# Group 0's q/k rows behind the first four tiles' tokens, and the first head's scores at tiles 7 to 11

## The chip, the cores and the metric

The kernel runs on one core of a Trainium2 chip. The metric is the device time of one execution in microseconds (us): 456.98 us as the median of three runs of the kernel before (456.95 to 459.09). Smaller is better.

## What is computed

The kernel is one transformer layer on 2 sequences of 1024 tokens of width 256, 2048 tokens in all. The same normalised tokens go through an attention with 16 heads of width 16 and an ALiBi bias, and through a mixture of 16 experts with 2 per token and one shared expert; both results are added to the input.

```python
x = L0_attn_hidden_states
xn = _layernorm(x, axis=-1)
x = x + _L0_attn_ref(xn, ...) + _L0_ffn_ref(xn, ...)
```

Inside the attention the scores are `q k / sqrt(16) + slope * (key - query)`, masked above the diagonal, then a softmax over the keys. The kernel takes the maximum of every row of scores first, and subtracts it inside the later score product. Inside the experts each chosen expert computes `silu(g) * u @ down`, weighted by the router.

## The kernel before, in words

**Stages.** First the tokens are normalised, the weights are split, and q, k and v are made for all tokens; the q and k parts are stored to a DRAM tensor, `qk_parts`. The router then gives every token two slots among 6144 sorted slots, and GpSimd (POOL) scatters the tokens there, with 32 indirect DMAs from L589, to the DRAM tensor `sorted_tokens`. The shared expert runs on TensorE (PE) beside that. Then comes the **tile loop**: 48 tiles (NT) of 128 sorted tokens, 12 (NTH) for each of the four heads of group 0. Last comes the attention over 8 groups (NG) of 4 heads.

**The tile loop.** The token tiles come through four buffers, `x_in`. SyncE's queue (SP) loads tiles 0 to 3 at once (L479) when the last scatter has landed (L470). Each later load, `next_tile` (L490), waits until PE has transposed the tile that held its buffer; so tile 7's load is issued when step 0 has transposed tile 3. PE first transposes tiles 0 and 1, makes gate and up products for both, and transposes tile 2 (L1286 to L1296). Then `tile_step` (L1247) is repeated: transpose the hidden values of tile k, transpose the tokens of tile k+3 (`tokens_in`, L1230), make the gate and up products of tile k+2 (L1242), and the down product of tile k (L1258). ScalarE (ACT) copies the transposes out of PSUM and makes the tanh; VectorE (DVE) copies the tile's output (L1022) and makes the hidden values (L1012, L1015). SP stores that output (`store_tile`, L475), and behind each of the first 24 stores it loads one piece of the q/k rows of groups 1 to 3 (L500).

**Group 0 beside the tiles.** The four heads of group 0 need the maxima of their scores before the attention starts. For head j, `first_scores` (L1261) is called after eight of the twelve tile steps, once for each query tile q; it multiplies 128 queries by (q+1)*128 keys into banks 6 and 7 of PSUM. DVE reduces that with `first_maxima` (L1026), which it reaches only after the output copy and the two hidden-value operations of the same step (L1037 to L1040). Each call but the first of all waits until the reduction of the call before is done, because all share the two banks:

```python
if first and n == 0:
    pe.wait_ge(s_first[0], LOADS * DMA)
if not (first and n == 0):
    pe.wait_ge(s_ff, n)
```

`FIRST_HEAD_AT` (L96) lists the tile at which the first head does query tile q; it was 4, 5, 6, 7, 8, 9, 10, 11. PE and DVE read the same list, and each runs every q whose entry is the current tile, in order.

**Group 0's rows.** The q and k rows of group 0 are 8 pieces (`load_piece`, L394), of 384, 256, 128 and 96 KB for q and 384, 256, 128 and 120 KB for k. POOL issues them (L606) after the scatter, the copies of v (L594), and waits for the shared expert's last product and for the stored parts (L602 to L605). Behind them POOL adds the output bias to the tokens (L613), and then waits for all tile outputs (L615) before its gathers (L623).

Of the kernel before, what the change touches and what calls it, by code (L numbers as in the profile page):

```python
# [25 lines left out]
NTH = NT // HG  # L26
SLOTS = NT * P
NG = B * H // HG
QT = S // P
# [63 lines left out]


FIRST_AT = [(q * NTH + NTH // 2) // QT for q in range(QT)]
FIRST_HEAD_AT = [NTH - QT + q for q in range(QT)]  # L96
LAST_HEAD_AT = list(range(QT))
FIRST_NEG_AT = QT + 1

# [48 lines left out]
def build(nc, x, qkv_w, qkv_b, out_w, out_b, slopes, gate_w, ebias, sg_w, su_w, sd_w, e_gu, e_dn,  # L148
          c_ident, c_perm, c_bf, c_pos, c_coef, c_last, c_row, y):
    ctx = ExitStack()  # L150
    with ctx:
# [3 lines left out]
        def sem(name):  # L155
            return ctx.enter_context(nc.semaphore(name))
# [161 lines left out]
        s_xin = [sem(f"tile_loaded{i}") for i in range(4)]  # L318
# [67 lines left out]
        DMA = 16  # L386
# [7 lines left out]
        def load_piece(queue, g, piece):  # L394

            side, t0, n = ROW_PIECES[piece]
            dst, order = (q_buf, k_buf)[side][g % NBUF], (Q_PARTS, K_PARTS)[side]
            done = (s_first, s_ld)[g // NBUF][g % NBUF]
            if n == 0:
                rows = (N_ALIBI, N_AUX)[side]  # L400
                queue.dma_start(dst[AUX0:AUX0 + rows, :, :],
                                auxd[side, g:g + 1, :, 0:rows, :].rearrange("g j r s -> r (g j) s")
                                ).then_inc(done, DMA)
                return
            if side == 0:
                p0 = order[t0]
                src = qkd[0, p0:p0 + 1, g:g + 1].rearrange("n g d j s -> (g d) n j s").broadcast_to([HD, n, HG, S])
            else:
                src = qkd[1, 0:n, g:g + 1].rearrange("n g d j s -> (g d) n j s")
            queue.dma_start(dst[HD * t0:HD * (t0 + n), :, :], src).then_inc(done, DMA)  # L410

        @block.sync
        def _(sp):
# [43 lines left out]
            for i in range(NQK):  # L457
                _, fc, tc = JOBS[QKJ[i]]
                side, g0 = fc // 2, tc // 2 * 4 + fc % 2 * 2
                cols = slice(tc % 2 * CH, (tc % 2 + 1) * CH)  # L460
                sp.wait_ge(s_res, i + 1)
                sp.dma_start(qkd[side, :, g0:g0 + 2, :, :, cols].rearrange("n g d j s -> (g d j) n s"),
                             parts[:, i % RING, :, :]).then_inc(s_parts[i % RING], DMA)
# [81 lines left out]
        def _(pool):  # L545
# [57 lines left out]
            pool.wait_ge(s_auxst, 4 * DMA)  # L603
            for i, stored in enumerate(s_parts):
                pool.wait_ge(stored, DMA * len(range(i, NQK, RING)))  # L605
            for piece in range(LOADS):  # L606
                load_piece(pool, 0, piece)

# [197 lines left out]
        def _(dve):  # L806
# [219 lines left out]
            def first_maxima(j, q, n):  # L1026

                dve.wait_ge(s_fr, n + 1)
                v.reduce_max(mx[:, 0, :].rearrange("p (j t) -> p j t", j=HG)[:, bass.ds(j, 1), q],
                             ps[:, 6 * CH:6 * CH + (q + 1) * P], axis=AX.X).then_inc(s_ff, 1)  # L1030

            def tile_steps(j, first, last):
                k = j * NTH
                for u in range(NTH):
# [3 lines left out]
                    for q in range(QT):  # L1038
                        if (FIRST_HEAD_AT if first else LAST_HEAD_AT if last else FIRST_AT)[q] == u:
                            first_maxima(j, q, j * QT + q)  # L1040
# [89 lines left out]
        def _(pe):  # L1130
# [130 lines left out]
            def first_scores(j, q, n, first):  # L1261
# [5 lines that stand above are left out]
                w = (q + 1) * P  # L1267
                qq = qs[0:K_MAX, 0, bass.ds(j, 1), q * P:(q + 1) * P].rearrange("p j s -> p (j s)")
                for c in range(0, w, CH):
                    e = min(w, c + CH)  # L1270
                    te.matmul(ps[:, 6 * CH + c:6 * CH + e], qq,  # L1271
                              ks[0:K_MAX, 0, bass.ds(j, 1), c:e].rearrange("p j s -> p (j s)"), start=True, stop=e < w)
                te.matmul(ps[:, 6 * CH + w - P:6 * CH + w], idb, mask_q, start=False, stop=True).then_inc(s_fr, 1)

            def tile_steps(j, first, last):
                k = j * NTH
                for u in range(NTH):
                    tile_step(k + u, u, NTH - u if last else NT, (j * (NTH // 4) + (u + 3) // 4 + 1) * DMA)
                    for q in range(QT):
                        if (FIRST_HEAD_AT if first else LAST_HEAD_AT if last else FIRST_AT)[q] == u:  # L1280
                            first_scores(j, q, j * QT + q, first)
# [145 lines left out]
```

## Time and profile before

| | us |
|---|---|
| median of three runs | 456.98 |
| the profiled execution, its own time | 456.31 |
| its span in the trace | 454.3 |

The span is the trace's time from the first to the last instruction, 2.0 us less than the execution's own time. Times of rows count from the span's start. PE is TensorE's matmul side and PEld its weight loads; a matmul's end is modelled, since matmuls are pipelined. "idle before <-" names what ended the idle time ahead of an instruction. The granted clock is 1.00 for 2.4 GHz and 0.50 for 1.2 GHz.

### The profile page before, as it was taken

What the parts mean: (1) busy time and instruction counts of PE and PEld (TensorE: products, weight loads), DVE (VectorE), ACT (ScalarE), POOL (GpSimd) and SP (SyncE); (2) the same over time, 40 slices, a digit from 0 to 9 for tenths busy, and PEclk for the clock granted to TensorE, in tenths of its full rate; (3) what the DMA queues carried; (4) which work ended last, traced back from release to release, by engine and by line L of the source; (5) the groups of instructions that cost most, each with busy time, mean ns of one, the idle gap of its engine ahead of it and who ended that gap; (6) DMA issues with size and microseconds to landing.
All of it is one profiled execution on the core that took longest, in us unless ns stands there. A gap on an engine that the chain in (4) does not pass through costs nothing.

```text
span 454.3 us, 8303 instructions
## 1 busy us (share of the span) xinstructions
PE 411.5 (91%) x2805; PEld 247.3 (54%) x2805; DVE 330.2 (73%) x891; ACT 241.2 (53%) x567; POOL 180.9 (40%) x200
## 2 busy tenths in 40 slices
PE   3589898844999999997999999999999999999995
PEld 3438787733767777774445354453545435435444
DVE  3778979460467666788987989789887998853356
ACT  1642465001433334333776868678676787766740
POOL 2291477776000000001888888888500103910000
PEclk9799999885999999999999999999999999999999
DMA  8888999995799994424218448183460310001212
GB/s 267 198 347 303 341 375 329 305 256 104 164 253 231 245 227 139 124 94 145 62 49 146 95 89 159 48 159 48 75 94 3 83 20 5 0 7 49 93 36 82
DMA packets 50490, 66.41 MB, mean 146 GB/s; under 512 B 12433, under 2 KB 43285, under 8 KB 48883
## 3 DMA queue, kind: packets, MB, share of 16 engines
q1 hardware_dynamic: 45667, 55.18, 45.3%
q0 software_dynamic: 3680, 10.31, 9.1%
q8 instruction: 23, 0.38, 0.4%
q10 hardware_dynamic: 1104, 0.41, 0.4%
q14 instruction: 16, 0.13, 0.1%
HBM read 39.30 MB, written 27.25 MB: 146 GB/s over the span
## 4 chain that ended last, share of the span: by engine, by line
PE 69%; DVE 10%; POOL 7%; DMA 7%; issue 3%; ACT 3%; SPq 0%; POOLq 0%; DVEq 0%
PE ps L1347 15%; PE ps L1331 14%; PE ps L1317 12%; PE ps L1242 10%; POOL sorted_tokens L589 7%; PE ps L1258 5%; DMA x_in<-sorted_tokens 4%; PE ps L1334 3%; PE ps L1369 2%; PE ps L1233 2%; DVE masked L1063 2%; PE ps L1271 2%; DMA x_sb<-x 2%; PE ps L1189 2%; ACT pt L782 1%
## 5 line engine op out<-in xcount | busy, mean ns | idle before, releaser
L782 ACT ACTIVATE pt<-ps 128x512 f32<-128x512 f32 (+3 forms) x384 | 159.1, 504 | 62.0 <-PE ps L1334 47.7
L1063 DVE CUSTOM_DVE_ANT_0 masked<-ps,above_row 128x384 bf16<-128x384 f32 (+3 forms) x168 | 85.5, 526 | 8.5 <-PE ps L1317 7.2
L1066 DVE TENSOR_REDUCE mx_lo<-ps 128x1 f32<-128x512 f32 x112 | 76.9, 686 | 13.9 <-PE ps L1317 13.9
L623 POOL DMA_INDIRECT yg<-sorted_outputs,slot_i x32 | 32.4, 1014 | 111.8 <-DMA sorted_outputs<-y_out 103.5
L1347 PE MATMUL ps<-pt,vg 128*32 128x512 f32 (+3 forms) x768 | 71.9, 492 | 0.0
L1331 PE MATMUL ps<-qk 111*128 111x512 bf16 (+3 forms) x192 | 58.3, 329 | 2.7 <-ACT pt L782 1.6
L1331 PE MATMUL ps<-qs,ks 111*128 111x512 bf16 (+3 forms) x192 | 59.9, 327 | 0.0
L1317 PE MATMUL ps<-qk 108*128 108x512 bf16 (+3 forms) x192 | 58.3, 327 | 0.2 <-DVE mx_lo L1066 0.2
L1242 PE MATMUL ps<-w_gu,hx 128*128 x192 | 53.1, 401 | 1.5 <-issue 1.2
L1334 PE MATMUL ps<-cbf 128*128 128x128 bf16 x256 | 53.8, 219 | 0.0
L1317 PE MATMUL ps<-ks,qs 108*128 108x512 bf16 (+3 forms) x144 | 43.7, 328 | 1.7 <-DVE y_out L1022 0.5
L755 ACT ACTIVATE hx<-ps 128x384 f32<-128x384 f32 (+1 forms) x48 | 22.9, 478 | 36.0 <-PE ps L1233 34.4
L589 POOL DMA_INDIRECT sorted_tokens<-xn,slot_i x32 | 32.0, 999 | 24.3 <-DVE slot_i L943 14.9
L1022 DVE COPY y_out<-ps 128x256 f32<-128x256 f32 x48 | 20.4, 424 | 28.5 <-PE ps L1258 28.4
L1347 PEld LDWEIGHTS ps<-pt,vg 128*32 128x32 f32 x768 | 20.0, 109 | 34.4 <-ACT pt L782 18.3
L1242 PEld LDWEIGHTS ps<-w_gu,hx 128*128 128x128 f32 x192 | 33.8, 195 | 7.8 <-issue 4.1
L1331 PEld LDWEIGHTS ps<-qk 111*128 111x128 bf16 x192 | 18.3, 97 | 24.5 <-ACT pt L782 13.3
L639 POOL TENSOR_SCALAR yg<-yg,gates 128x256 f32<-128x256 f32 x32 | 30.1, 941 | 3.0 <-DMA yg<-sorted_outputs,slot_i 1.8
L1258 PE MATMUL ps<-w_dn,hx 128*128 x96 | 30.3, 397 | 0.9 <-ACT hx L755 0.9
L1334 PEld LDWEIGHTS ps<-cbf 128*128 128x128 bf16 x256 | 25.1, 98 | 10.0
L1233 PE MATMUL ps<-ident,x_in 128*128 128x128 f32 x96 | 19.2, 283 | 11.5 <-DMA x_in<-sorted_tokens 11.5
L1317 PEld LDWEIGHTS ps<-qk 108*128 108x128 bf16 x192 | 18.3, 98 | 20.3 <-DVE mx L1063 6.5
(183 smaller groups left out, 690.4 us busy)
## 6 DMA issues: line engine op xcount, KB each, us to landing
sorted_tokens<-y_out SPq DMA_DIRECT2D x12, 512.0 KB, 4.9
qk_parts<-parts SPq DMA_DIRECT2D x16, 384.0 KB, 4.5
x_in<-sorted_tokens SPq DMA_DIRECT2D x48, 128.0 KB, 4.3
sorted_outputs<-y_out SPq DMA_DIRECT2D x48, 128.0 KB, 2.3
qk<-qk_parts SPq DMA_DIRECT2D x8, 384.0 KB
w_gu<-e_gu SPq DMA_DIRECT2D x1, 2816.0 KB, 13.6
x_sb<-x SPq DMA_DIRECT2D x4, 512.0 KB, 8.4
w_dn<-e_dn SPq DMA_DIRECT2D x1, 2048.0 KB, 7.8
```

What stands on the lines that cost most here:

```text
L589: g_.indirect_dma_start(out=xsd, out_offset=bass.IndirectOffsetOnAxis(ap=slot_i[:, k, t:t + 1], axis=0), in_=xn[:, t, :], in_offset=None). ...
L623: g_.indirect_dma_start(out=yg[:, n % 4, :], out_offset=None, in_=ysd, in_offset=bass.IndirectOffsetOnAxis(ap=slot_i[:, k, t:t + 1], axis= ...
L639: g_.tensor_scalar(yg[:, n % 4, :], yg[:, n % 4, :], gates[:, k, t:t + 1], None, ALU.mult).then_inc(s_gw, 1)
L782: sc.activation(pt[:, s % 4, j, lo:CH], bank(n % 3)[:, lo:CH], ACT.Exp).then_inc(s_exp, 1)
L1063: v.tensor_tensor_reduce(masked[:, n % 4, 0:w], src[:, 0, :], above_row[:, CH - w:], 1.0, NEG, ALU.add, ALU.max, dst).then_inc(s_mxf, 1)
L1066: v.reduce_max(dst, src, axis=AX.X).then_inc(s_mxf, 1)
L1242: ins = te.matmul(bank(2 + w, 2 * F), hx[:, 1 - w, 1 + c, :], w_gu[:, bass.ds(e, 1), c, :].rearrange("p o f -> p (o f)"), start=c == 0, st ...
L1258: te.matmul(bank(4 + w, D), hx[:, w, 0, :], w_dn[:, bass.ds(e, 1), :].rearrange("p o f -> p (o f)"), start=True, stop=True).then_inc(s_dn, 1)
L1317: ins = te.matmul(out[:, at:at + w], q_buf[g % NBUF][0:K_MAX, j, qt * P:(qt + 1) * P], k_buf[g % NBUF][0:K_MAX, j, c0:c1], start=True, sto ...
L1331: ins = te.matmul(out[:, lo:CH], k_buf[g % NBUF][0:K_EXP, j, kb * P:(kb + 1) * P], q_buf[g % NBUF][0:K_EXP, j, qc * CH + lo:(qc + 1) * CH] ...
L1334: ins = te.matmul(out[:, lo:lo + P], idb, mask_k, start=False, stop=True)
L1347: ins = te.matmul(ps[32 * j:32 * j + 32, OUT_BANK * CH + lo:(OUT_BANK + 1) * CH], vg[:, par, kb, j, :], pt[:, s % 4, j, lo:CH], start=kb = ...
```

## The change

POOL waits, before it issues the 8 pieces of group 0's rows, until the loads of tiles 0 to 3 have landed in `x_in`. The list of the first head's scores becomes 7, 8, 8, 9, 9, 10, 10, 11: query tile 0 at tile 7, tiles 1 and 2 at tile 8, 3 and 4 at tile 9, 5 and 6 at tile 10, and 7 at tile 11, as before.

```diff
-FIRST_HEAD_AT = [NTH - QT + q for q in range(QT)]
+FIRST_HEAD_AT = [NTH - (QT + 2 - q) // 2 for q in range(QT)]
...
             for i, stored in enumerate(s_parts):
                 pool.wait_ge(stored, DMA * len(range(i, NQK, RING)))
+            for loaded in s_xin:
+                pool.wait_ge(loaded, DMA)
             for piece in range(LOADS):
                 load_piece(pool, 0, piece)
```

## Rows read from the trace of the kernel before

**Rows 1.** The page: busy time of PE, share of the span, instructions
```profile
PE 411.5 (91%) x2805; PEld 247.3 (54%) x2805; DVE 330.2 (73%) x891; ACT 241.2 (53%) x567; POOL 180.9 (40%) x200
```

**Rows 2.** Chain of waits, 90 to 126 us: start us, us, what
```profile
91.36 4.85 DMA sorted_tokens<-xn,slot_i
...
96.61 11.36 DMA x_in<-sorted_tokens
...
108.01 0.69 PE ps L1233 x2
...
119.63 6.01 DMA x_in<-sorted_tokens
```

**Rows 3.** Line L473, the loads issued at 96.2, 105.1 and 108.7 us
```profile
L473 SPq DMA_DIRECT2D x_in<-sorted_tokens x1: 338/338/338, 96.2 to 96.2; - x1
DMA to landing us min/median/max: 8.0/8.0/8.0
...
L473 SPq DMA_DIRECT2D x_in<-sorted_tokens x1: 320/320/320, 105.1 to 105.1; - x1
...
DMA to landing us min/median/max: 3.5/3.5/3.5
...
L473 SPq DMA_DIRECT2D x_in<-sorted_tokens x1: 320/320/320, 108.7 to 108.7; - x1
...
DMA to landing us min/median/max: 2.0/2.0/2.0
```

**Rows 4.** Timeline of POOL, then DMA issues with KB and us to landing
```profile
93.43 1.64 POOL L410 DMA_DIRECT2D qs<-qk_parts  x3
...
97.14 0.62 POOL L401 DMA_DIRECT2D ks<-aux_rows  x1
...
ks<-aux_rows POOLq DMA_DIRECT2D x1, 120.0 KB, 10.7
```

**Rows 5.** Windows: start:end, us, busy (count) by engine, clock, DMA share, GB/s
```profile
100.00:102.00 2.00, 0.00 (x0) 0.00 (x0) 0.18 (x2) 0.00 (x0) 1.67 (x1) 0.50 0.99 159
...
116.00:120.00 4.00, 4.00 (x23) 3.16 (x22) 2.23 (x8) 1.68 (x6) 0.00 (x0) 1.00 0.55 131
120.00:124.00 4.00, 3.94 (x22) 3.09 (x22) 2.28 (x10) 1.92 (x5) 0.00 (x0) 1.00 1.01 238
124.00:128.00 4.00, 3.39 (x18) 2.42 (x17) 1.47 (x6) 1.07 (x4) 0.00 (x0) 1.00 1.15 237
```

**Rows 6.** Timeline of SP and of PE, from the first loads to step 4
```profile
96.22 18.54 SPq L473 DMA_DIRECT2D x_in<-sorted_tokens  x8
...
109.18 3.77 PE L1242 MATMUL ps<-w_gu,hx 128*128 x8 [0.48 <-issue]
...
113.86 0.33 PE L1250 MATMUL ps<-ident,hh 128*128 128x128 f32 x1 [0.47 <-ACT hx L745]
...
121.30 0.38 PE L1233 MATMUL ps<-ident,x_in 128*128 128x128 f32 x2
```

**Rows 7.** Timeline: the reductions of q 1, 3, 5, and PE's next step
```profile
125.12 0.28 PE L1250 MATMUL ps<-ident,hh 128*128 128x128 f32 x1
...
126.01 0.42 DVE L1029 TENSOR_REDUCE mx<-ps 128x1 f32<-128x256 f32 x1
...
130.03 0.28 PE L1250 MATMUL ps<-ident,hh 128*128 128x128 f32 x1
...
130.81 0.68 DVE L1029 TENSOR_REDUCE mx<-ps 128x1 f32<-128x512 f32 x1
...
134.14 0.28 PE L1250 MATMUL ps<-ident,hh 128*128 128x128 f32 x1
...
134.81 0.95 DVE L1029 TENSOR_REDUCE mx<-ps 128x1 f32<-128x768 f32 x1
```

**Rows 8.** Costliest groups, POOL: busy, mean ns, idle before and its end
```profile
L623 POOL DMA_INDIRECT yg<-sorted_outputs,slot_i x32 | 32.4, 1014 | 111.8 <-DMA sorted_outputs<-y_out 103.5
```

## The prediction

> **What bounds the kernel now.** I read the page first: PE is busy for 91% of the span [rows 1], so a gain has to come from a stretch in which PE waits. The chain of waits shows one such stretch that touches the change [rows 2]. The last scatter lands at 96.21 us (91.36 + 4.85), SP then issues the token loads, and PE does not transpose tile 1 before 108.01, when that tile's 128 KB have been under way for 11.36 us. The load's own line says how much of that is not the load: tile 0 took 8.0 us, while loads issued later took 3.5 and 2.0 us [rows 3]. Beside the slow ones lies POOL's traffic. POOL issues group 0's 8 pieces, 1752 KB, from 93.43 to 97.76, and the last lands 10.7 us after 97.14, at 107.8 [rows 4], just when tile 1 gets through. So the tokens that PE waits for share the DMA engines with rows that nobody needs before tile 4. The windows add two things [rows 5]: PE does nothing from 100 to 102 and its granted clock is at 0.50 there, and from 120 on the DMA share is at 1.0 (238 GB/s), because the pieces of groups 1 to 3, the tile loads and the stores go on together, while from 116 to 120 it is at 0.55. The DMA engines therefore have some idle time behind the present stall and little after 120. In the loop PE is busy for 4.00 of 4.00 us, and 3.94 of 4.00 in the next window: there its own instructions set the pace, at about 1.75 us a step without scores ((121.30 - 114.0) / 4 = 1.8, tile 3's transposes standing at about 114.0, just behind 113.86) [rows 6].
>
> **The change part by part.** *First tokens earlier.* Tiles 0 to 3 now go with no rows beside them. A single load alone took 2.0 us, one beside the last of the rows 3.5 [rows 3]; four come in a row, so I take 2.5. Tile 1, issued at about 96.6, is transposed at about 99.2 instead of 108.01: 8.8 us earlier (between 7.8 and 9.3). The last scatter may gain too, since its 4.85 us lie beside the first pieces [rows 2, 4]; no row shows a scatter alone. It gains nothing if the pieces did not hold it, and no more than 4.85 - 2.0 = 2.8 if it lands as fast as a load alone. I take nothing, and keep up to 1 us for the range, as other loads ran beside it as well.
>
> *The clock.* Behind the stall, the 8 gate and up products took 3.77 us [rows 6] at a half clock. At the full clock that is at most halved, to 1.9. Whether the clock falls in a pause of 2 to 3 us is not in the trace: it was at 0.50 after a pause of 4 us and more. So the gain lies between nothing and 1.9 us. I take nothing, since the next term covers it.
>
> *The rows now collide with later tokens.* Step 0 stood at 113.86 [rows 6] and moves to about 105.1 (8.8 earlier), or 103.2 with a full clock. POOL sees tile 3's tokens at about 100 (the loads are issued some 0.4 us apart, 96.22 and 96.6 for the first two [rows 2, 6], so the fourth at about 97.5, plus 2.5) and issues the pieces from there. From first issue to last landing they took 14.4 us before (93.43 to 107.8) [rows 4]; without the scatter and the four loads between them they may take 10. So they occupy the engines from about 101 to somewhere between 110 and 114.5, and I take 112.5. Tiles 4 and 5 are requested when tiles 0 and 1 are transposed, at 99 to 100, ahead of nearly all pieces. Tile 6 is requested at about 104 and tile 7 behind step 0: its load was issued at the end of the eight that run from 96.22 to 114.76, 0.9 us after step 0 began [rows 6], so now at about 106. These meet the rows, and a load beside rows took 8.0 to 11.4 us [rows 2, 3]. Tile 7 lands between 109.5 (3.5 us) and 117.4 (11.4); I take 113.0, just behind the rows, as tile 1 did. Step 4 needs it. Step 4's token transposes stood at 121.30 [rows 6] and come at 113.0: of the 8.8 us, 8.2 or 8.3 are left; I count 8.2. With no stall they would stand at 112.5, or 110.5 with a full clock.
>
> At this place a rule bears on the sum. The rows show loads slowed while rows are in flight, and fast when they are not. The Trainium skill (DMA: Bandwidth & Descriptors, section "Issuing engines are not separate DMA queues") states that DMAs started by any engine run on the same 16 DMA engines and interleave. By the rows taken alone the sum is the one below; by the rule taken to its end, the moved rows slow every load beside them until the backlog has drained, which is the second rival.
>
> *The first head's scores.* The products are the same, so PE's work moves from tiles 4 to 6 to tiles 8 to 10 at no cost. The new part is a wait. In tiles 8, 9 and 10 the second query tile can start only when DVE has reduced the first, and DVE gets to that only behind the output copy and the hidden values of that step. Behind the wait on PE stand the next step's transposes and products, and ACT and DVE wait for those. Rows of before tell when PE could have gone on and when the reduction ended [rows 7]. For q = 1 PE went on at 125.12 and the reduction ended at 126.43 (126.01 + 0.42): 1.31 us. For q = 3 it is 130.03 against 131.49: 1.46. For q = 5, 134.14 against 135.76: 1.62. Together 4.4 us, and about 0.05 for each hand-over: 4.5. The bounds are 0, if these steps wait for tokens anyway, and about 6, if PE also restarts its pipeline each time. I take 4.5. The second reduction of each pair is done before PE's next output is, as a step is 1.75 us and the longest takes about 1.1.
>
> *Edits at nothing.* The wait on POOL also holds back the bias addition (L613) by some 7 us; POOL sits idle for 103.5 us until the last outputs are stored [rows 8], which covers it. If that cover were gone it would cost those 7 us. SP's queue has the same instructions. The wait on group 0's rows, now ahead of tile 7's score at about 120, finds them landed at 112.5 or 114.5. The stall of about 0.6 us at the load of 6.01 us [rows 2] (3.39 of 4.00 us busy [rows 5]) I leave as it is.
>
> The sum is -8.2 + 4.5 = -3.7 us. What follows the tile loop waits for its last outputs and moves along whole. Against the profiled execution's 456.31 us it gives 452.6; the median of the runs is 0.67 higher, so 453.3 us.
>
> **The rivals.** *Nothing collides (faster still).* If tiles 6 and 7 come in time and the clock holds, step 4 stands at 110.5, 10.8 us earlier, and the wait at the load of 6.01 us goes too (0.6): -10.8 - 0.6 + 4.5 = -6.9, or 450.1. For it: tiles 4 and 5 are asked for before the rows, and the DMA engines are at 0.55 from 116 to 120 [rows 5]. Against it: the rows' 10 us must lie somewhere, and the present loads beside them took 8.0.
>
> *The backlog goes on into the loop (slower).* SP's loads of tiles 6 to 11 would share the engines with the rows, then with stores and group 1's pieces, which begin as soon as step 0 is done. At 11.4 us for tile 7, step 4 stands at 117.4: a gain of 3.9. If the next round of four loads takes 8.0 each in place of 6.0 [rows 2, 3], the loop waits 2.0 us more. With the pairs' 4.5 this is -3.9 + 2.0 + 4.5 = +2.6, or 459.6. It decides from where step 4 comes later than 116.8, since then less than 4.5 us is saved. For it: the DMA share of 1.0 after 120. Against it: an idle DMA of before now works, and PE's waits at tiles 8 to 10 give the loads time back, so that both prices are not paid in full. By the same rule of the skill, this is the interleaving carried through.
>
> *The change doesn't do what it says.* If the first loads are late for another reason than the rows, they land at 104 to 108 as now, the rows follow until about 122, and the pairs still cost 4.5, with some 2 us for tiles 6 and 7: 463.5. Against it: nothing else large is in flight there, and loads just after the rows took 2.0 us [rows 3].
>
> **How the numbers follow.** About 0.5%, or 2.3 us, is what a measurement of this kernel can tell from no change: under 454.7 is faster, over 459.3 slower. I give the forecast 0.54 (451 to 455.5 by its bounds; 0.46 of it faster), nothing collides 0.18, the backlog 0.23 (456 to 461, and 0.13 of it slower), and the last 0.05. That makes faster 0.64, same 0.18, slower 0.18. The range runs from 449.8, the first rival with a little of the scatter's gain, to 459.0, within the backlog's case; it leaves out some 0.05 below and 0.15 above.
>
> **What would show it.** In the profile of the changed kernel the four first loads should land in 2 to 3 us, tile 1 be transposed near 99, and step 4's tokens near 113, with a wait on a load at tile 6 or 7 ahead of it. PE should wait for DVE's reduction three times, 1.3 to 1.6 us each. The rows should land by 115. The forecast is wrong if step 4 comes after 116.8, if more than 1 us of waits on loads follows it, if the pairs cost far from 4.5, or if the time from the loop's end to the end of the span changes.

## The result, and the profile after

The changed kernel takes 458.19 us (median of 20 runs, 455.87 to 460.41), the kernel before 456.59 beside it (20 runs, 452.20 to 459.27). The ratio is 1.0049, with a 95% interval from 1.0028 to 1.0071: slower by 0.5%, some 2.2 us (1.3 to 3.2). The forecast was 453.3 us. The ratios, here and below, leave out runs more than 1.5% above the fastest of their kernel, such as two of these 20 before (the median without them is 456.13) and, below, one of 591.84 us among the six with the scores alone.

The chain of waits of the changed kernel between 92 and 115 us answers [rows 2] (start us, us, what).

```profile
92.03 4.75 DMA sorted_tokens<-xn,slot_i
...
97.19 2.18 DMA x_in<-sorted_tokens
99.41 0.45 PE ps L1235 x2
99.89 0.39 ACT hx L747
100.28 0.56 issue
100.84 3.78 PE ps L1244 x8
104.62 0.44 PE ps L1235 x2
105.07 9.38 DMA x_in<-sorted_tokens
114.49 0.44 PE ps L1235 x2
```

Three of its token loads, by their line, answer [rows 3].

```profile
L473 SPq DMA_DIRECT2D x_in<-sorted_tokens x1: 338/338/338, 96.8 to 96.8; - x1
DMA to landing us min/median/max: 2.0/2.0/2.0
...
L473 SPq DMA_DIRECT2D x_in<-sorted_tokens x1: 320/320/320, 105.1 to 105.1; - x1
DMA to landing us min/median/max: 9.4/9.4/9.4
...
L473 SPq DMA_DIRECT2D x_in<-sorted_tokens x1: 319/319/319, 106.4 to 106.4; - x1
DMA to landing us min/median/max: 8.2/8.2/8.2
```

The wait on POOL does what it says. Tile 0's load lands in 2.0 us in place of 8.0, and tile 1 is transposed at 99.41 in place of 108.01 [rows 2]. But the load of 11.36 us on the chain has a successor: tile 6's, asked for at 105.1, takes 9.4 us. PE does steps 0 to 2 meanwhile, and in step 3 it cannot transpose tile 6 before 114.49. Tile 7's load, asked for at 106.4, lands at 114.6. PE's timeline has the two pauses, before tile 0 and before tile 6:

```profile
98.91 0.94 PE L1235 MATMUL ps<-ident,x_in 128*128 128x128 f32 x4 [2.05 <-DMA x_in<-sorted_tokens]
...
114.49 0.44 PE L1235 MATMUL ps<-ident,x_in 128*128 128x128 f32 x2 [1.37 <-DMA x_in<-sorted_tokens]
```

POOL's timeline, against [rows 4], shows what lies beside the late loads: the rows are issued from 100.98 and the last lands at 104.69 + 9.5 = 114.2.

```profile
100.98 1.63 POOL L410 DMA_DIRECT2D qs<-qk_parts  x3 [6.82 <-DMA x_in<-sorted_tokens]
...
104.69 0.61 POOL L401 DMA_DIRECT2D ks<-aux_rows  x1
```

The DMA issues give KB and us to landing of that last one.

```profile
ks<-aux_rows POOLq DMA_DIRECT2D x1, 120.0 KB, 9.5
```

The windows (columns as in [rows 5]) show the same stretch from the engines' side.

```profile
100.00:104.00 4.00, 3.16 (x8) 2.55 (x9) 1.36 (x7) 0.55 (x2) 3.02 (x6) 0.50 0.71 168
104.00:108.00 4.00, 3.53 (x11) 2.42 (x10) 0.57 (x2) 1.15 (x3) 4.00 (x5) 0.50 1.01 164
...
112.00:116.00 4.00, 2.04 (x10) 1.21 (x9) 1.20 (x4) 0.95 (x3) 2.59 (x2) 1.00 1.05 208
```

From 104 to 108 the DMA share is at 1.0 while only 164 GB/s move, and PE is busy for 2.04 of 4.00 us from 112 to 116. The granted clock falls here too: it is 0.97 from 98 to 100 and 0.50 from 100 to 102, after PE had been busy for 0.86 of 2.00 us from 96 to 98 and for 0.85 from 98 to 100.

Last the pairs, in the timeline, against [rows 7]. PE's wait on the reduction of the first score stands in brackets on the line of the second score of each pair.

```profile
127.48 0.41 DVE L1031 TENSOR_REDUCE mx<-ps 128x1 f32<-128x256 f32 x1
...
127.95 0.34 PE L1273 MATMUL ps<-ks,qs 108*128 108x384 bf16 x1 [1.20 <-DVE mx L1031]
...
131.18 0.68 DVE L1031 TENSOR_REDUCE mx<-ps 128x1 f32<-128x512 f32 x1
...
131.92 0.45 PE L1273 MATMUL ps<-ks,qs 108*128 108x512 bf16 x2 [1.36 <-DVE mx L1031]
...
135.14 0.95 DVE L1031 TENSOR_REDUCE mx<-ps 128x1 f32<-128x768 f32 x1
...
136.15 0.55 PE L1273 MATMUL ps<-ks,qs 108*128 108x512 bf16 x2 [1.52 <-DVE mx L1031]
```

PE waits 1.20, 1.36 and 1.52 us, 4.08 together. These count from the modelled end of the product before. Counted as the prediction does, from where PE could have started its next instruction (0.06 us behind the start of that product, as at 124.67 and 124.73), they are 1.35, 1.52 and 1.68, 4.55 together. One table puts this in order. It gives the start of a tile step, that is, of the transpose of its hidden values in PE's timeline, for the steps that tell the stretches apart. Step 47 is the last.

| step | before | after | difference |
|---|---|---|---|
| 0 | 113.86 | 105.52 | -8.34 |
| 3 | 119.38 | 112.85 | -6.53 |
| 4 | 121.19 | 116.91 | -4.28 |
| 8 | 130.03 | 124.73 | -5.30 |
| 12 | 138.55 | 138.79 | +0.24 |
| 47 | 207.00 | 208.34 | +1.34 |

The 8.3 us gained at step 0 shrink to 4.3 at step 4: 1.8 go by step 3, behind steps 0 and 1 at the half clock, and 2.3 in step 3, which waits for tile 6. The pairs take 5.5 between steps 8 and 12, and 1.1 more is lost behind step 12, with a wait on a token load in step 25. The span, 455.4 against 454.3, has the same 1.1 to 1.3 us.

### The profile page after: what moved, and what is told of

Read it like the earlier page. It is cut to its first block, busy times and chain, and to the rows that moved or that the text cites. A ratio compares the mean times of both kernels' runs of the same rounds, so it can differ in the third digit from the quotient of the medians.

```text
span 455.4 us, 8305 instructions
## 1 busy us (share of the span) xinstructions
PE 414.0 (91%) x2805; PEld 248.7 (55%) x2805; DVE 330.9 (73%) x891; ACT 241.2 (53%) x567; POOL 180.8 (40%) x200
## 4 chain that ended last, share of the span: by engine, by line
PE 68%; DVE 14%; DMA 10%; ACT 3%; issue 3%; POOL 2%; SPq 0%; DVEq 0%; ACTq 0%
PE ps L1349 15%; PE ps L1333 14%; PE ps L1319 12%; PE ps L1244 9%; PE ps L1260 4%; DMA x_in<-sorted_tokens 4%; PE ps L1336 3%; DMA qk_parts<-parts 3%; PE ps L1371 2%; PE ps L1235 2%; DMA x_sb<-x 2%; DVE part_r L870 2%; DVE masked L1065 2%; POOL sorted_tokens L589 2%; PE ps L1191 2%
## 5 line engine op out<-in xcount | busy, mean ns | idle before, releaser
L1244 PE MATMUL ps<-w_gu,hx 128*128 x192 | 54.3, 409 | 2.6 <-issue 1.4
L752 ACT ACTIVATE te_h<-ps 128x128 f32<-128x128 f32 x48 | 13.3, 278 | 28.1 <-PE ps L1244 28.1
```

The lines of the kernel that those rows point to most:

```text
L1244: ins = te.matmul(bank(2 + w, 2 * F), hx[:, 1 - w, 1 + c, :], w_gu[:, bass.ds(e, 1), c, :].rearrange("p o f -> p (o f)"), start=c == 0, st ...
```

## The experiments

Theory A says that the time is what these two parts make of it: the wait gains about 4 us behind the collision, the pairs cost more than that. Its rival B says that the DMA engines set the pace of the first 24 tiles whatever PE does. A second question is what made 4 of the 8.3 us: the half clock, the rows, or the pieces of the other groups.

**The scores alone.** The rows are loaded where they were.

```diff
-            for loaded in s_xin:
-                pool.wait_ge(loaded, DMA)
```

> The rows of group 0 are loaded where they were, and only the list of the first head's scores is the new one (7, 8, 8, 9, 9, 10, 10, 11). Theory A (the pairs cost what the earlier tokens gain): three waits of PE on the reduction, 1.2 to 1.5 us each beside idle weight loads of 1.4 to 1.75, 4.5 to 5.5 us in all, and the kernel is slower than before by 4.5 to 5.5 us. Theory B (the DMA engines set the pace of the first 24 tiles, whatever PE does): the waits at the pairs take the place of waits on loads, and it is slower by 2 us or less.

Measured: 462.65 us against 455.65 beside it, ratio 1.0168 (1.0114 to 1.0222), 5 to 10 us slower. The waits of the stretch from 96 to 145 us, in total, times and longest:

```profile
PE ps L1271 <- DVE mx L1029: 4.1, 3, 1.5
```

Theory B falls: its bound was 2 us. Theory A's 4.5 to 5.5 us touch the lower end of the interval; step 47 stands 5.3 later. The three waits of PE are those of the changed kernel, 4.1 us. Steps 8 to 12 take 14.05 us in place of 8.52, 5.5 more. By the changed kernel's timeline some 4.5 of that are the waits, counted from PE's next start, and 0.7 the products of query tiles 1 to 3, which now stand there. Steps 4 to 8, which lost them, give nothing back: 8.71 us against 8.84, since PE meets waits on token loads there (steps of 2.61 and 2.50 us at 5 and 6). So here the work that moved did cost something.

**The wait alone.** The list is 4 to 11 again.

```diff
-FIRST_HEAD_AT = [NTH - (QT + 2 - q) // 2 for q in range(QT)]
+FIRST_HEAD_AT = [NTH - QT + q for q in range(QT)]
```

> POOL waits for the first four tiles' tokens, and the first head's scores stay at tiles 4 to 11, one each. Theory A: step 4 stands at about 117 as in the changed kernel, the rows have landed by 114.5 and the score at about 118 finds them there, no pair waits, and the kernel is faster than before by 3.5 to 5 us. Theory B: waits on token loads appear at tiles 5 to 16 in place of the pairs, and the time is that of before, within 2 us.

Measured: 452.30 against 455.65, ratio 0.9917 (0.9885 to 0.9949): 2.3 to 5.2 us faster, as theory A has it. Step 4 stands at 117.25, step 8 at 125.56 and step 47 at 203.42. The two parts alone, -0.8% and +1.7%, add up to +0.9%; together they gave +0.5%, which the intervals allow.

**Is it the clock?** Twelve products of 512 columns, which nobody reads, keep PE busy before tile 0's tokens and before the first gate product: in the changed kernel first, then in the kernel with the wait alone.

```diff
-            pe.wait_ge(s_sha, 2)
+            pe.wait_ge(s_sha, 4)
+            keep_busy(9)
             for k in range(2):
                 tokens_in(k, k, (k + 1) % 2, DMA).then_inc(s_hxt, 1)
-            pe.wait_ge(s_sha, 4)
+            keep_busy(3)
```

> The changed kernel with 12 products of 512 columns added, whose result nobody reads, in PE's pause before tile 0's tokens and before the first gate product. Theory A1 (the half clock costs 1.8 us at steps 0 to 2 and is not paid again): the granted clock stays at 1.00, the 8 gate and up products take about 2 us in place of 3.78, step 0 stands 2 us earlier, and 1 to 2 us are left at the end. Theory A2 (tile 6's load, which lands behind the rows, swallows it): step 4 stays within 0.7 us of where it is in the changed kernel, and so does the time.

> The wait on POOL, the scores at tiles 4 to 11, and the 12 added products. Theory A1: 1 to 2 us below the kernel with the wait alone, 5 to 7 us below before. Theory A2: the same as the kernel with the wait alone. Theory B: all three within 2 us of before.

The changed kernel with them has ratio 1.0055 (1.0024 to 1.0087), the one with the wait alone 0.9929 (0.9900 to 0.9958): neither differs from its kernel without them (1.0049 and 0.9917) by more than the intervals allow. The windows of the first show that the clock was kept.

```profile
100.00:102.00 2.00, 1.90 (x9) 1.20 (x8) 0.00 (x1) 0.47 (x2) 1.32 (x3) 1.00 0.37 122
102.00:104.00 2.00, 1.32 (x9) 0.75 (x7) 1.15 (x4) 0.77 (x3) 2.00 (x5) 1.00 1.16 225
```

Step 0 stands at 103.25 in place of 105.52, but step 8 at 125.55 (124.73 without them), and in the other kernel at 125.56, the very time of the wait alone. Theory A2 holds in the time. Its mark at step 4 missed: that step came 5.3 us earlier (111.65), and the stall stands one or two steps later. What ends it is the landing of a load, tile 7's at 115.5 in the first kernel, and not work of PE.

**Are later rows better?** POOL also waits for tiles 4 to 6; the pairs stay.

```diff
-            for loaded in s_xin:
-                pool.wait_ge(loaded, DMA)
+            for u, loaded in enumerate(s_xin):
+                pool.wait_ge(loaded, DMA if u == 3 else 2 * DMA)
```

> The changed kernel, but POOL also waits for the tokens of tiles 4 to 6 before it issues group 0's rows. Theory M (the rows' time in the DMA engines is only moved from loads to later loads): tile 6's load lands in about 2 to 3 us in place of 9.4, steps 3 and 4 stand 2 us earlier, tiles 7 to 10 are late instead, step 8 stands within 1 us of the changed kernel's 124.7, and the time is the changed kernel's within 1.5 us. Theory C (only tile 6's collision costs): step 8 stands 2 us earlier and the time is 2 us below the changed kernel's.

Measured: 461.99 against 455.36, ratio 1.0146 (1.0106 to 1.0186). Both theories missed: step 8 stands at 130.74, 6 us later than in the changed kernel. The loads by their line:

```profile
L473 SPq DMA_DIRECT2D x_in<-sorted_tokens x1: 341/341/341, 109.1 to 109.1; - x1
DMA to landing us min/median/max: 13.5/13.5/13.5
...
L473 SPq DMA_DIRECT2D x_in<-sorted_tokens x1: 346/346/346, 113.6 to 113.6; - x1
DMA to landing us min/median/max: 15.5/15.5/15.5
```

Tiles 4 to 7 now land in 2 us, but tiles 8 to 11 (the lines show the first and the last of them) are asked for behind the first rows and beside group 1's pieces, and take 13.5 to 15.8 us. All four buffers are under way at once, and PE's step 5, which needs tile 8, takes 12.51 us. The rows took 18.2 us themselves, from 107.11 to 125.3, in place of 13.2. Which part of this the four loads have and which the pieces was not tried.

**Two scores in one tile without the wait.** Query tiles 0 and 1 share tile 6, and 2 and 3 tile 7, each pair in two banks; the others go one by one.

```diff
-FIRST_HEAD_AT = [NTH - (QT + 2 - q) // 2 for q in range(QT)]
+FIRST_HEAD_AT = [6, 6, 7, 7, 8, 9, 10, 11]
...
-                if not (first and n == 0):
-                    pe.wait_ge(s_ff, n)
                 w = (q + 1) * P
+                b0 = 6 + (q % 2 if first and q < 4 else 0)
+                free = n - 1 if first and 0 < q < 4 else n
+                if free:
+                    pe.wait_ge(s_ff, free)
```

> The wait on POOL stays, and two of the first head's scores still share a tile, but only query tiles 0 and 1 at tile 6 and 2 and 3 at tile 7, each pair in two separate banks, so that PE needs no reduction between the two; query tiles 4 to 7 go one each at tiles 8 to 11. Theory A (what costs in the pairs is PE's wait on DVE for the banks): no step is as long as 3 us behind step 8, and the time is that of the kernel with the wait alone, 2.5 to 4.5 us below before. Rival D (two reductions in one step cost DVE time that everything waits for): the steps with pairs are 1 us longer or more, and the time is 1.5 us or more above the kernel with the wait alone.

Measured: 453.27 against 455.36, ratio 0.9957 (0.9926 to 0.9987). The timeline of PE shows the second pair of products right behind the first, 0.23 us apart.

```profile
125.59 0.33 PE L1276 MATMUL ps<-ks,qs 108*128 108x384 bf16 x1
...
125.82 0.38 PE L1276 MATMUL ps<-ks,qs 108*128 108x512 bf16 x1
```

The steps with pairs take 1.98 and 2.19 us, in the kernel with the wait alone 1.91 and 2.20, and steps 8 to 12 take 8.69 against 8.50. So by the steps rival D falls: two reductions in a step cost nothing here, and the wait for the banks is gone with the second bank. This is shown for query tiles 0 to 3, whose scores fit one bank, and not for the longer pairs of the changed kernel. The time agrees less well: the gain, 0.6 to 3.4 us, lies a little under the one expected, and by the ratios the kernel is some 1.8 us above the one with the wait alone, as rival D had it. In the profiles the difference is 2.4 us of span. Step 8 has 0.5 of it, behind a last scatter that landed 1.2 us later; most of the rest comes behind step 12, where both kernels do the same. Its cause was not tried.

**Is it the pieces of the other groups?** With the scores at 4 to 11, SP's pieces begin behind tile 10; then the same with the added products.

```diff
-                if k < (NBUF - 1) * LOADS:
-                    load_piece(sp, 1 + k // LOADS, k % LOADS)
+                if 10 <= k < 10 + (NBUF - 1) * LOADS:
+                    load_piece(sp, 1 + (k - 10) // LOADS, (k - 10) % LOADS)
```

> The wait on POOL, the scores at tiles 4 to 11 one each, and SP's pieces for groups 1 to 3 begin behind the store of tile 10 in place of tile 0 and end at tile 33. Theory M (rows, pieces, loads and stores together fill the engines until step 8): the loads of tiles 8 to 12 land in 2 to 5 us in place of 5 to 8, step 8 stands 1 to 3 us earlier than 125.56, and the time is 1 to 3 us below the kernel with the wait alone. Rival R (group 0's rows alone set it): step 8 stays within 0.7 us, and so does the time.

> As the kernel with the later pieces, with the 12 added products that keep PE's clock up. Theory M: the half clock is still covered by the rows' time in the engines, and the time is that without the products, within 1 us. Theory A1: with the engines relieved the clock counts, and it is 1 to 2 us faster.

Measured: 0.9924 (0.9896 to 0.9953) and 0.9931 (0.9901 to 0.9961). From tile 11 on the loads land in 2.1 us, but step 8 stands at 125.22, 0.34 earlier, and the time is that of the wait alone (0.9917): rival R holds, and theory M's gain does not come. With the products step 8 stands at 124.10, 1.1 earlier than without them, and the time does not show it. So neither the half clock nor the pieces, taken away alone, gives back more than 0.4 us at step 8 in the kernel with the wait alone, and both together 1.5. That leaves the rows, which the next kernels spread.

**Spreading the rows.** If a load behind all the rows waits for them, the rows belong between the loads. To the two-bank kernel: five of POOL's pieces each wait for one more tile's landing; then SP's pieces begin behind tile 8 as well; then the added products as well.

```diff
             for piece in range(LOADS):
+                if piece >= 3:
+                    pool.wait_ge(s_xin[(piece + 3) % 4], ((piece + 3) // 4 + 1) * DMA)
                 load_piece(pool, 0, piece)
```

> The kernel with two banks (scores at 6, 6, 7, 7, 8, 9, 10, 11), with POOL's pieces spread: the first three behind tiles 0 to 3 as before, and each of the other five behind the landing of one more tile, 6 to 10. Theory M (a load asked for behind all the rows lands only with them, so the rows have to go between the loads): the loads of tiles 6 to 10 land in 3 to 6 us each in place of 9.4, no wait of PE on a load is over 2 us, step 8 stands 2 to 5 us earlier than 126.1, and the time is 2 to 5 us below that kernel's. Rival T (what counts is the total work of the engines until step 8, whatever its order): step 8 stays within 1 us, and so does the time.

> As the spread kernel, and SP's pieces for groups 1 to 3 begin behind the store of tile 8. Theory M: fewer transfers beside the spread rows, step 8 at 119 to 122, and 4 to 6 us below the two-bank kernel. Rival T: only now, with the engines relieved, does the spreading help; more than 2 us below the spread kernel.

> As the kernel before in this list, with the 12 added products that keep PE's clock up. Theory A1 (the clock counts where loads do not cover it): 1 to 2 us less. Theory A2: the same within 0.7 us.

Measured: 1.0106 (1.0056 to 1.0156), 0.9910 (0.9874 to 0.9945) and 0.9881 (0.9835 to 0.9927), where the two-bank kernel had 0.9957. The first missed both expectations. Its waits from 100 to 145 us:

```profile
PE ps L1278 <- DMA ks<-aux_rows: 8.1, 1, 8.1
...
PE ps L1238 <- DMA x_in<-sorted_tokens: 2.8, 1, 2.8
```

The loads of tiles 6 and 7 do get quicker, 3.4 and 2.3 us (step 4 stands at 111.89 in place of 118.46), while those of tiles 8 to 10 still take 6.5 to 8.0. The pieces now wait for loads that are themselves late, the last is issued at 120.48, and PE waits 8.1 us for the rows at tile 6. With SP's pieces later, the loads of tiles 6 to 10 take 2.8 to 5.5 us, that wait is 3.6 us and the kernel is fast. So theory M had the loads right only then, and left out the rows' own date: step 8 stands at 124.22 in place of 119 to 122, and the gain on the two-bank kernel is some 2 us in place of 4 to 6. The first two together are the case of rival T, in which the spreading helps only with the engines relieved. The added products bring step 8 to 123.31; the two intervals overlap, and A1 and A2 are not decided.

**Spreading them by requests.** In the last of these kernels, the last five pieces go out as tiles 2 to 6 are transposed.

```diff
-                    pool.wait_ge(s_xin[(piece + 3) % 4], ((piece + 3) // 4 + 1) * DMA)
+                    pool.wait_ge(s_hxt, piece)
```

> As the spread kernel with the later pieces of SP and the added products, but POOL's last five pieces go out earlier, one behind the transposes of each of tiles 2 to 6 (when the next token load is asked for) in place of behind the landing of tiles 6 to 10. Theory M: the last piece is issued near 110 in place of 116 and the rows have landed before the score at tile 6, so that PE's wait of 4 to 5 us for them goes; the token loads land in 4 to 7 us, step 8 stands at 118 to 121 in place of 123.3, and the time is 2 to 4 us below that kernel's. Rival T (the rows' time in the engines is the same wherever they go): what PE no longer waits for rows it waits for tokens, step 8 stays within 1 us, and so does the time.

Measured: 447.94 against 455.01, ratio 0.9861 (0.9803 to 0.9920), the lowest of all, though its interval overlaps that of the kernel before it. POOL's last piece in its timeline:

```profile
110.32 0.59 POOL L401 DMA_DIRECT2D ks<-aux_rows  x1 [1.19 <-PE ps L1238]
```

Its landing, in the DMA issues:

```profile
ks<-aux_rows POOLq DMA_DIRECT2D x1, 120.0 KB, 7.6
```

The rows land at 117.9, no wait for them is left, PE's waits on token loads are 0.9 us, and step 8 stands at 121.16, within the expected 118 to 121 but for 0.2. That is 2.15 earlier than in the kernel before it, although the first token load went out 1.8 later, so rival T falls at step 8. In the time it is not decided: the ratios of the two differ by 0.0020, some 0.9 us, where theory M said 2 to 4 and rival T less than 1.

Where each kernel stands at three steps, from PE's timelines:

| kernel | step 0 | step 8 | step 47 | ratio to before |
|---|---|---|---|---|
| before | 113.86 | 130.03 | 207.00 | 1 |
| changed | 105.52 | 124.73 | 208.34 | 1.0049 |
| scores alone | 113.73 | 129.68 | 212.34 | 1.0168 |
| wait alone | 105.04 | 125.56 | 203.42 | 0.9917 |
| rows behind tile 6 | 104.83 | 130.74 | 214.08 | 1.0146 |
| two banks | 105.85 | 126.09 | 205.17 | 0.9957 |
| spread by requests | 104.01 | 121.16 | 198.81 | 0.9861 |

## Why the prediction was wrong

The forecast had the two sides right in kind, and one of them in size. In its own terms, -8.2 + 4.5 was said, and -4.3 + 4.5 was there at step 12 (+0.24 in the table); 1.1 us more came behind that. The step that failed is the collision of the rows with later tokens.

- *First tokens earlier* held: tile 1's transposes 8.60 us earlier against 8.8 said. The last scatter gained nothing (4.75 us against 4.85), as taken.
- *The rows collide with later tokens* is the step that failed. Step 4's token transposes were put at 113.0, 8.2 or 8.3 us earlier; they stand at 117.02, 4.28 earlier. The rows were put at 101 to 112.5 and took 13.2 us, from 100.98 to 114.2. Tile 7 landed at 114.6 and not at 113.0. And the sum went from that landing straight to step 4: it passed over tile 6, which it had also put beside the rows and which step 3 needs. Tile 6 landed as late, with 9.4 us, and from its transposes at 114.49 PE had to wait for the copy out of PSUM and make the products, and began step 4 2.4 us later. The prediction's own sign of being wrong, step 4 behind 116.8, came.
- *The clock* fell to 0.50 in steps 0 and 1 and cost 1.8 us by step 3, but nothing at the end, as was argued: what kept it at 1.00 left step 8 at 125.55 and 125.56 in the two kernels. The Trainium skill (TensorE: Matmul & The Clock Gate, section "Why this matters for your kernels") advises against long idle gaps of TensorE between bursts of products. Here filling the gaps gave 2.3 us at step 0 and none at step 8.
- *The first head's scores* held. The waits are 4.55 us as the prediction counts them, against 4.5. Steps 8 to 12 grew by 5.5 us and steps 4 to 8 shrank by 1.0, which leaves the 4.5 that were said. That the work moves at no cost is in part luck: with the scores alone the steps that lost it gave back 0.1, since token loads held PE there, and the term measures 5.4.
- *Edits at nothing* held: the rows were there before the score at tile 7, and nothing waited for POOL's later bias addition. From the start of step 47 to the end of the span it is 247.1 us, and 247.3 before.
- *The rivals.* The backlog rival gave 459.6 for a measured 458.2 and had 0.23. Its figure for step 4, 117.4, was the better one; its further wait of 2.0 us on the next loads did not come (steps 4 to 8 took 7.82 us), so that its total is near in part by luck. What it took from the Trainium skill (DMA: Bandwidth & Descriptors, "Issuing engines are not separate DMA queues"), that DMAs of any engine run on the same DMA engines and interleave, agrees with the runs as far as SP's loads beside POOL's rows took 9.4 and 8.2 us. "Nothing collides" fell with the same loads.

Open stays the 1.1 us behind step 12. In the changed kernel step 25, with a wait on a token load, takes 3.21 us against 2.02 before. The two other kernels with both parts, the one with added products and the one with rows behind tile 6, have a long step there as well (2.92 and 2.87); the last three with spread rows have it too (2.73 to 2.91). The wait alone and the scores alone do not (2.02 and 2.10). So it is not of one execution; what brings it was not tried. Steps 12 to 47 as a whole take 68.3 to 70.4 us in the profiles of all these kernels, 68.5 before and 69.5 changed, so that 1.1 us there is not out of the ordinary.

## What to carry to other kernels

A transfer that is moved out of one wait has to be followed to where it goes: its 13 us in the DMA engines then lie beside other loads, and in the changed kernel the two loads asked for behind its first pieces landed with its last (114.5 and 114.6, the rows at 114.2). The lowest time here came with its pieces issued between the loads, early enough for its own date. And when two scores share one buffer and the reduction that frees it stands last in another engine's step, putting both into one step cost 1.2 to 1.5 us of waiting; a second bank took that away for scores that fit one.

## What the runs showed of the hardware that was not expected

While the rows are under way the DMA engines are as full at less than half the rate: in the changed kernel 164 GB/s at a share of 1.01 from 104 to 108, where the window from 90 to 96 moved 362 at 0.99. A load asked for there behind the first rows, which another queue had issued, took 8.2 to 9.4 us for its 128 KB, and in the kernel with the rows behind tile 6, with four loads and other pieces under way, up to 15.8, against 2.0 for the first tile.
